# Biases and a residual as products of TensorE, key stacks of 2 KB pieces, and new loads in a two-layer transformer kernel

### Which function is being tuned?

```python
# layer 0
out = attention(heads(query) @ wq, heads(ctx) @ wk, heads(ctx) @ wv, mask)   # softmax(scores / 16)
x = layernorm(out @ w_out + b_out + query, g1, beta1)
x = layernorm(relu(x @ w_ff1 + b_ff1) @ w_ff2 + b_ff2 + x, g2, beta2)
# layer 1
h = layernorm(x, ln1_g, ln1_b);  x = x + mha(h, h, h, sa_..., tgt_mask)      # each with bq, bk, bv, bo
h = layernorm(x, ln2_g, ln2_b);  x = x + mha(h, ctx, ctx, ca_..., None)
h = layernorm(x, ln3_g, ln3_b)
return x + relu(h @ ff_w1 + ff_b1) @ ff_w2 + ff_b2
```

### What does the change do?

The sums of residual and bias on POOL go (steps rx and rs, tile res). Each bias row is split into a high and a low part (bh on ACT, bl on DVE), placed in two rows of bias_rows, and added by a product of ones with that tile (bias_product) that opens the PSUM group of v, o and ff2; in ff2 of layer 0 the residual is added by two further products of turned with the identity. y is then d + y in place; ff2 of layer 0 is not evicted at all: the statistics and lz read PSUM. The values are evicted by ACT instead of DVE. k_stack is laid out by half and then by slot, so that a row's copy goes in pieces of 2 KB. ctxT1 and xT1 are issued after the ones of the first stack, the loads are gated otherwise, rows0 and rows2 go and biases comes. The assumed costs and the priorities are new, so each engine's steps stand in a new order.

```diff
-BY_TOKEN = ("rows0", "rows1", "rows2")
-ROWS = {"rows0": ["b_res0", "g0", "be0", "b_ff0"],
-        "rows1": ["g1", "be1", "b_o1", "bv1"],
-        "rows2": ["bv2", "b_o2", "b_ff1"],
-        "turns": [f"{n}{l}" for n in ("g", "be") for l in TURNED]}
-RI = {n: i for i, n in enumerate(sum((ROWS[k] for k in BY_TOKEN), []))}
-ROWS_OF = {n: k for k in BY_TOKEN for n in ROWS[k]}
+BIASES = ["b_res0", "b_ff0", "b_o1", "b_o2", "b_ff1", "bv1", "bv2"]
+ROWS = {"rows1": ["g1", "be1"], "biases": BIASES, "turns": [f"{n}{l}" for n in ("g", "be") for l in TURNED]}
+RI = {n: i for i, n in enumerate(ROWS["rows1"])}
+HI_ROW, LO_ROW = 0, 32
...
-AFTER = {"ctx0": ("skh", 0, 0), "ctx1": ("skh", 0, 0), "w_out": ("skh", 0, 0), "mask1": ("skh", 0, 0),
-         "rows0": ("sql", 0, 1), "x0": ("sql", 0, 1), "x1": ("sql", 0, 1),
-         "ff1_00": ("sql", 0, 1), "ff1_01": ("sql", 0, 1), "ff2_0": ("sn", 0, 0, 1), "rows1": ("pv", 0, 0, 1),
+AFTER = {"ctx0": ("skh", 0, 0), "mask1": ("skh", 0, 0), "x0": ("sql", 0, 1), "w_out": ("sql", 0, 1), "ctx1": ("sql", 0, 1), "x1": ("sn", 0, 0, 1), "ff1_00": ("sn", 0, 0, 1),
+         "ff1_01": ("sn", 0, 0, 1), "ff2_0": ("sn", 0, 1, 0), "rows1": ("pv", 0, 0, 1),
          "qkv1": ("split", "ff1_01", 0, 3), "wo": ("pv", 0, 0, 3), "qkv2": ("split", "qkv1", 0, 5),
-         "rows2": ("split", "qkv1", 0, 5),
          "ff1_10": ("split", "qkv2", 0, 5), "ff1_11": ("split", "qkv2", 0, 5), "ff2_1": ("split", "ff1_11", 0, 3)}
...
-        k_stack = sb("k_stack", [P, LANES, SLOTS, HALVES, S], F32R)
+        k_stack = sb("k_stack", [P, LANES, HALVES, SLOTS, S], F32R)
...
-        res = sb("res", [P, LANES, TT, E])
+        bias_rows = sb("bias_rows", [P, len(BIASES), E], F32R)
+        bias_ones = sb("bias_ones", [P, P], F32R)
...
+        bias_raw = ff2_w[:, 0].rearrange("p k e -> p (k e)")[:, 0:len(BIASES) * E]
+        bias_high = qkv_w[:, 2:4].rearrange("p n a k e -> p (n a k e)")[:, 0:len(BIASES) * E]
...
-                        eng.dma_start(k_stack[own + r:own + HROWS:PARTS, s, :, h].bitcast(F32),
+                        eng.dma_start(k_stack[own + r:own + HROWS:PARTS, s, h].bitcast(F32),
                                       src[own:own + HROWS, part].bitcast(F32)).then_inc(k_stacked[kind, s].sem, 16)
...
-                         ("mask0", mask0_raw, dram["mask0"].partition_broadcast(MAX_ROWS)),
-                         ("ctxT1", ctxT_raw[1], dram["ctxT"][1]), ("xT1", xT(1), dram["xT"][1])]
+                         ("mask0", mask0_raw, dram["mask0"].partition_broadcast(MAX_ROWS))]
                 for n, dst, src in loads:
                     sp.dma_start(dst, src).then_inc(landed[n], 16)
 
                 sp.wait_ge(ones_row, 1)
                 set_ones(sp, 0)
+                for n, dst, src in [("ctxT1", ctxT_raw[1], dram["ctxT"][1]), ("xT1", xT(1), dram["xT"][1])]:
+                    sp.dma_start(dst, src).then_inc(landed[n], 16)
...
-                nc.gpsimd.memset(v_ones[:], 1.0)
-                nc.gpsimd.memset(minus_half[:], -0.5).then_inc(ones_set, 1)
+                nc.gpsimd.memset(minus_half[:], -0.5)
+                pool.wait_ge(k_zeroed[0], 1)
+                nc.gpsimd.memset(k_stack[:, 1].bitcast(F32), 0.0).then_inc(k_zeroed[1], 1)
+                nc.gpsimd.memset(v_ones[:], 1.0).then_inc(ones_set, 1)
                 pool.wait_ge(ones_set, 1)
-                nc.gpsimd.memset(k_stack[:, 1].bitcast(F32), 0.0).then_inc(k_zeroed[1], 1)
                 pool.wait_ge(ones_row, 1)
                 set_ones(pool, 1)
-                row_at = {k: slice(RI[ROWS[k][0]], RI[ROWS[k][-1]] + 1) for k in BY_TOKEN}
-                loads = {**{k: (row[:, row_at[k]].rearrange("p r e -> p (r e)"), dram[k].partition_broadcast(P)) for k in BY_TOKEN},
+                nc.gpsimd.memset(bias_ones[:].bitcast(F32), 1.0).then_inc(biases_cleared, 1)
+                nc.gpsimd.memset(bias_rows[:].bitcast(F32), 0.0).then_inc(biases_cleared, 1)
+                loads = {"rows1": (row[:].rearrange("p r e -> p (r e)"), dram["rows1"].partition_broadcast(P)),
...
+                        if l == "ff2_0":
+                            pool.wait_ge(biases_low, 1)
...
-                    elif kind == "rx":
-                        wait_input("pool", pool, f"x{s}", ROWS_OF["b_res0"])
-                        if s == 0:
-                            nc.gpsimd.tensor_tensor(row[:, RI["be0"]], row[:, RI["be0"]], row[:, RI["b_ff0"]], ALU.add
-                                                    ).then_inc(shifts_summed, 1)
-                        for t in range(TT):
-                            last = nc.gpsimd.tensor_tensor(res[:, s, t], x_tok[:, s, t], row[:, RI["b_res0"]], ALU.add)
-                        last.then_inc(res_ready.sem, 1)
...
-                    elif kind == "rs":
-
-                        if l < 2:
-                            pool.wait_ge(ln_done.sem, ln_done.after(("ln", l, s, TT - 1)))
-                        else:
-                            for t in range(TT):
-                                made = ("o", l - 2, s, t)
-                                pool.wait_ge(evac(made).sem, evac(made).after(made))
-                        if l == 0:
-                            pool.wait_ge(shifts_summed, 1)
-                            for t in range(TT):
-                                last = nc.gpsimd.tensor_tensor(res[:, s, t], hx[:, s, t], row[:, RI["g0"]], ALU.mult)
-                            last.then_inc(gained.sem, 1)
-                            pool.wait_ge(gained.sem, gained.after(step))
-                            src, b = res, "be0"
-                        else:
-                            src, b = y, {1: "b_o1", 3: "b_o2", 4: "b_ff1"}[l]
-                        wait_input("pool", pool, ROWS_OF[b])
-                        for t in range(TT):
-                            last = nc.gpsimd.tensor_tensor(res[:, s, t], src[:, s, t], row[:, RI[b]], ALU.add)
...
+                for at in (HI_ROW, LO_ROW):
+                    act.dma_start(bias_raw[at:at + 1], dram["biases"].rearrange("(a n) -> a n", a=1)
+                                  ).then_inc(landed["biases"], 16)
...
+                    elif kind == "bh":
+                        wait_input("act", act, "biases")
+                        act.wait_ge(biases_cleared, 2)
+                        hi, lo = (slice(at, at + 1) for at in (HI_ROW, LO_ROW))
+                        nc.scalar.activation(bias_rows[hi].rearrange("p n e -> p (n e)"), bias_raw[hi], ACT.Copy
+                                             ).then_inc(biases_high, 1)
+                        nc.scalar.activation(bias_high[lo], bias_raw[lo], ACT.Copy).then_inc(biases_high, 1)
+                    elif kind == "v":
+                        act.wait_ge(dense_full.sem, dense_full.after(step))
+                        nc.scalar.activation(v_ones[:, s, :, :, 0:HD], d.rearrange("p t (h e) -> p t h e", h=H), ACT.Copy
+                                             ).then_inc(ev, 2)
...
+                    elif kind == "bl":
+                        lo = slice(LO_ROW, LO_ROW + 1)
+                        dve.wait_ge(biases_high, 2)
+                        dve.wait_ge(biases_cleared, 2)
+                        nc.vector.tensor_tensor(bias_rows[lo].rearrange("p n e -> p (n e)"), bias_raw[lo],
+                                                bias_high[lo].bitcast(F32), ALU.subtract).then_inc(biases_low, 1)
...
-                    elif kind == "v":
-                        wait_input("dve", dve, ROWS_OF[f"bv{l}"])
-                        dve.wait_ge(dense_full.sem, dense_full.after(step))
-                        for t in range(TT):
-                            last = nc.vector.tensor_tensor(
-                                v_ones[:, s, t, :, 0:HD], d[:, t].rearrange("p (h e) -> p h e", h=H),
-                                row[:, RI[f"bv{l}"]].rearrange("p (h e) -> p h e", h=H), ALU.add)
-                        last.then_inc(ev.sem, 2)
...
-                        stream = {("o", 0): ("rx", 0, s), ("ff2", 0): ("rs", 0, s), ("o", 1): ("rs", 1, s),
-                                  ("o", 2): ("rs", 3, s), ("ff2", 1): ("rs", 4, s)}[kind, l]
-                        dve.wait_ge(res_ready.sem, res_ready.after(stream))
                         t = step[3]
-                        nc.vector.tensor_tensor(y[:, s, t], d[:, 0], res[:, s, t], ALU.add).then_inc(ev.sem, 2)
+                        if kind == "o" and l == 0:
+                            wait_input("dve", dve, f"x{s}")
+                        nc.vector.tensor_tensor(y[:, s, t], d[:, 0], y[:, s, t], ALU.add).then_inc(ev.sem, 2)
                     elif kind == "ls":
 
                         t = step[3]
                         src = (("o", 0, s, t), ("ff2", 0, s, t), ("ln", 1, s, t), ("o", 1, s, t), ("o", 2, s, t))[l]
-                        made = ln_done if l == 2 else evac(src)
+                        made = dense_full if l == 1 else ln_done if l == 2 else evac(src)
```

(144 more changed lines are left out.)

19 lines of the change are left out of this document (removed), and 68 rows, old and new, of the table BONUS.

### What did one profiled run look like?

One profiled execution on the slowest core, in us unless ns is written; L12 is line 12 of the kernel. 1 busy time (PEld: TensorE's weight loads), 2 busy tenths in 40 slices (PEclk: granted clock), 3 DMA queues, 4 the chain that ended last, 5 costly groups with the idle time before them and its releaser, 6 DMA issues.

```text
span 253.2 us, 3881 instructions; the slowest of 8 cores (248.7 to 253.2 us)
## 1 busy us (share of the span) xinstructions
PE 219.1 (87%) x1419; PEld 155.1 (61%) x1419; DVE 150.2 (59%) x324; ACT 89.6 (35%) x182; POOL 85.9 (34%) x138
## 2 busy tenths in 40 slices
PE   5639999299699979687999999969997999999995
PEld 2315565274598969335665666845775457688774
DVE  7419989526442753946658865648864895824101
ACT  5501644157132330211152354710187046530420
POOL 8734058937638386596100003010310002103000
PEclk9967999889799999977999999997999999999999
DMA  6775269452000402720830000070123000000001
GB/s 164 203 225 166 107 178 294 124 154 67 0 3 8 179 3 85 246 83 12 283 126 3 5 6 4 22 232 3 54 74 131 0 3 5 0 0 23 21 0 41
DMA packets 10897, 21.11 MB, mean 83 GB/s; under 512 B 1716, under 2 KB 5732, under 8 KB 10624
## 3 DMA queue, kind: packets, MB, share of 16 engines
q0 software_dynamic: 2896, 10.75, 14.1%
q1 hardware_dynamic: 5936, 6.70, 8.9%
q10 hardware_dynamic: 2048, 3.43, 4.0%
HBM read 10.45 MB, written 0.52 MB: 43 GB/s over the span
## 4 chain that ended last, share of the span: by engine, by line
PE 38%; issue 17%; DVE 7%; POOL 6%; DMA 3%; ACT 2%; ACTq 0%; DVEq 0%; POOLq 0%
PE dense_ps L1158 11%; PE dense_ps L1345 7%; PE score_ps L1189 5%; PE pv_ps L1366 4%; PE score_ps L1198 3%; PE score_ps L1203 3%; PE dense_ps L1326 3%; DVE m_tok L1063 3%; DMA q_stack<-qT 2%; POOL qkv_w L824 2%; DMA k_stack<-kT 1%; POOL rstd L869 1%; POOL qkv_w L822 1%; DVE hx L1147 1%; ACT hid L966 1%
## 5 line engine op out<-in xcount | busy, mean ns | idle before, releaser
L1063 DVE TENSOR_REDUCE m_tok<-score_ps 128x2 f32<-128x512 f32 x96 | 59.1, 682 | 23.1 <-PE score_ps L1198 22.9
L978 ACT ACTIVATE probs<-score_ps 128x512 f32<-128x512 f32 x96 | 49.9, 602 | 40.2 <-PE score_ps L1203 40.0
L1198 PE MATMUL score_ps<-k_stack,q_stack 128*128 128x512 f32 x96 | 45.0, 556 | 10.0 <-DMA q_stack<-qT 7.9
L1203 PE MATMUL score_ps<-q_stack,k_stack 128*128 128x256 f32 x192 | 41.4, 340 | 5.4 <-DMA q_stack<-nmT 5.1
L869 POOL TENSOR_TENSOR rstd<-vare,minus_half 128x2 f32<-128x2 f32 x10 | 7.5, 754 | 105.7 <-DVE vare L1126 105.7
L1203 PEld LDWEIGHTS score_ps<-q_stack,k_stack 128*128 128x128 f32 x192 | 31.4, 199 | 12.0 <-DMA q_stack<-nmT 6.9
L1110 DVE TENSOR_TENSOR y<-dense_ps,res 128x256 f32<-128x256 f32 x20 | 8.5, 424 | 46.1 <-PE dense_ps L1345 22.1
L1198 PEld LDWEIGHTS score_ps<-k_stack,q_stack 128*128 128x128 f32 x96 | 19.8, 213 | 17.8 <-issue 11.4
L1345 PE MATMUL dense_ps<-ff_w,hid 128*128 128x256 f32 x128 | 28.5, 380 | 0.4 <-ACT hid L966 0.4
L1158 PE MATMUL dense_ps<-hT,ff_w 128*128 128x256 f32 x192 | 25.8, 292 | 3.2 <-DVE hT L1050 2.2
L1210 PE MATMUL dense_ps<-warm_in 128*128 128x512 bf16 x73 | 26.3, 447 | 2.2 <-DVE qT L1035 1.1
(11 more groups left out here) (99 smaller groups left out, 272.8 us busy)
## 6 DMA issues: line engine op xcount, KB each, us to landing
q_stack<-qT ACTq DMA_DIRECT2D x12, 256.0 KB, 3.8
ff_w<-in_ff POOLq DMA_DIRECT2D x4, 512.0 KB, 5.8
ff_w<-in_ff POOLq DMA_DIRECT2D x2, 1024.0 KB, 8.6
k_stack<-kT SPq DMA_DIRECT2D x16, 128.0 KB, 2.5
q_stack<-qT SPq DMA_DIRECT2D x6, 256.0 KB, 4.0
ff_w<-in_qkv POOLq DMA_DIRECT2D x2, 768.0 KB, 5.9
k_stack<-ctxT SPq DMA_DIRECT2D x8, 128.0 KB, 3.8
row<-in_rows POOLq DMA_DIRECT2D x2, 512.0 KB, 9.2
```

Source lines behind the costliest of these rows:

```text
L978: nc.scalar.activation(probs[:, use % 2, 2 * kt + k::4], score_ps[:, BANK[step]], ACT.Exp, scale=HD ** -0.5).then_inc(probs_ready.sem, 1)
L1063: nc.vector.tensor_reduce(m_tok[:, s, hs, t, j::HSLOTS], score_ps[:, BANK[step]], AX.X, ALU.max).then_inc(max_taken.sem, 1)
L1198: return nc.tensor.matmul(bank_, q_stack[:, s, slot, P * t:P * t + P], k_stack[:, s, slot], start=(l != 1), stop=True)
L1203: mm = nc.tensor.matmul(bank_[:, h], k_stack[:, s, slot, h, P * kt:P * kt + P], q_stack[:, s, slot], start=(l != 1), stop=(l != 1 or h == 1))
```

### How fast was the old version?

| | |
|---|---|
| time, median of 3 runs | 264.72 us (255.53 to 266.24) |
| the profiled execution | 254.7 us |
| its span, slowest core | 253.2 us |
| spans of all cores | 248.7 to 253.2 us |
| PE / DVE / ACT / POOL busy | 219.1 / 150.2 / 89.6 / 85.9 us |
| warm_in products in PE's time (L1210, the large group) | 26.3 us |
| sums on POOL (res and row, 25 in all) | 18.1 us |
| DMA packets, under 2 KB | 10897, 5732 |

### What was expected?

PE was taken to bound the middle of the kernel (125 to 165 and 178 to 215 us), and waits the rest. From 254.7 us, 8 gained and 2.5 added gave 249.2; predicted 249 us, between 243 and 257.

### Faster or slower?

The kernel now needs 1.6% more time.

The changed kernel took 258.91 us (median of 4 runs, 258.38 to 259.80); the ratio to the kernel before is 1.0165, with a 95% interval of 1.0094 to 1.0236: slower by 1.65%, clear of the noise, but less than 2%. Runs in which the cores of one die ran at a lower clock and some per cent longer are left out of that ratio, and two of the first three of before were such, so 264.72 us is not the time to compare with. In a later comparison, the first one of the experiments, the median of the kernel before over 15 runs was 255.72 us.

The account below looks back on a forecast made before the run.

Parts of the forecast that it names:

- I take them as hidden: Bias split: three passes over 1,792 elements in a row, near 1.7 us each, assumed to add no time.
- The 2 us that the opening should give: Opening, first score product at 17.08 us: longer pieces and two loads issued later should give 2 us.
- The gain of 4 us between 84 and 125 us and of 2 us later: Without POOL's sums, splits and rstd come earlier, 4 us; later y no longer waits for res, 2 us.
- the terms of the sum without the opening: Gains of 4 us and 2 us from sums taken off POOL, against 2.5 us for PE's added products.
- Two readings under that step: That nearly all of POOL's 18.1 us of sums stand before 125 us, and that y waits for res.
- That the sums hold up the splits and the power: Before 125 us, POOL's sums delay weight splits, which keep POOL until 97.90 us, and the rstd behind; 4 us.
- The price of the bias products: 28 bias and 8 residual products on PE, 4.8 us, of which 2.5 us cannot fall into waits.
- The strongest way to the other side: Bias split and loads disturb the first softmax, new order opens holes, POOL sums off the path: 261 us; slower, chance 0.12.

Follow-up runs that it names:

- the first one of the experiments: The changed kernel with only the bias split's passes moved later in ACT's and DVE's orders; 252.54 us, ratio to the kernel before 0.9889.

### Why was the prediction wrong?

The prediction was 249 us, 243 to 257, from 254.7 for the kernel before: faster by over 2% with a chance of 0.52, within 2% with 0.36. Measured were 258.91 us, 1.65% more than before, so outside the range and the other way. The main cause is a helper at the head of ACT's order: the first maximum came 10.0 us late, and with the split of the biases moved out of the way 6.9 of them and 6.4 us of the kernel's time came back.

- **The step that failed is "I take them as hidden", of the three passes that split the biases.** Their length was right: 1.70 us twice on ACT and 2.02 on DVE, for 1.7 each. Their place was not looked at. ACT works its steps in order; the first pass stood ahead of the evictions of context and query and waited 8.43 us for POOL's memset of the bias rows, until 14.61. The first maximum came at 28.66 us for 18.64. With the split moved behind those evictions it came at 21.81, and the kernel took 252.54 us, 6.4 less. This is the main cause. By the Trainium skill, PSUM — Partial Sum Buffer, section "Engine vs sequencer instructions", the queues of ScalarE, VectorE and GpSimdE are strict FIFO; the trace agrees, as the context had landed in time (the same eviction ran at 6.44 us once the split was moved) and ran at 18.05.
- **The 2 us that the opening should give, from longer pieces and two loads issued later, were not there either.** POOL's new order of memsets cost 2.1 us of its own: 252.54 went to 250.40 us with it put back. In the changed kernel the memset of the second key stack started 2.9 us later than before (5.53 for 2.64), and a DVE cast beside it took 3.57 us for 0.83; with the split alone mended the first low key part left POOL behind all memsets, at 15.21 us, and with POOL's opening put back at 9.21. By the Trainium skill, SBUF — State Buffer, section "Who interferes with whom", a cast can take the port pair that VectorE shares with GpSimd, and whichever issues first blocks the other for its whole instruction. The trace agrees for one memset: it ran from 5.53 to 9.04 and the cast ended at 9.12. On two of the eight cores the cast was held through the next memset too and took 5.31 us, so there the block lasted longer than one instruction. With the split and these memsets both mended the first maximum came at 19.23 us, still not sooner than before. The later loads stand against the gain there: ACT waited 2.1 to 3.2 us for lane 1's context, for 0.2 to 0.8 before, with the query's eviction behind it; what that costs the kernel was not measured. Pieces of 2 KB alone, in the kernel before, gave a ratio of 1.0024 (0.9975 to 1.0074).
- **The gain of 4 us between 84 and 125 us and of 2 us later, from sums taken off POOL, was put in the wrong place.** With the opening mended the changed kernel is at 250.40 us, by its ratio of 0.9823 some 4.5 below before, against 3.5 by the terms of the sum without the opening. That the size comes near is luck, as nothing was gained in those stretches. The gain arose by 51 us: lane 0's first output product ended 3.6 us sooner, the second attention's first exponential 3.0 (123.14 for 126.13) and the last product 2.8. The hole that went was a wait for a 16 KB copy of maxima, 7.75 us from issue to use, behind loads that kept the DMA engines busy at 0.95. Two loads issued later and one power moved forward, in the kernel before with all its sums, gave a ratio of 0.9879 (0.9784 to 0.9975) for the 0.9823 (0.9783 to 0.9862) of the mended change. The intervals overlap: how much the sums are worth by themselves stays open.
- **Two readings under that step were wrong.** Of the 18.1 us of sums not "nearly all" stand before 125 us, but 12.4; 5.8 come later. And in the trace of the kernel before no wait of a y step is put down to res: they end with the product (39.4 us in 16 waits), or their end is not shown (6.7 us in 2).
- **That the sums hold up the splits and the power was not the whole mechanism.** What the runs showed beside it is that they slow DVE: a DVE product of 0.42 us took 1.99 us where it ran beside POOL's sums, in the kernel before with the two loads late and the power forward. In the kernel before itself one such product took 0.84 us; what this costs in all was not priced.
- **The price of the bias products was nearly right**: 2.5 us were allowed for them and the residual's; without the 28 bias products the kernel took 1.6 us less (250.40 to 248.81). The eight of the residual were not priced.
- **The strongest way to the other side named the bias split**, with 261 us, but laid it on the first softmax and on holes in the full stretches. Those were as full as before: 39.84 of 40.00 us from 125 to 165 us for 39.97. It was ahead of the first softmax that the split cost, and that was to be read in the kernel: the split's wait for two memsets and the place of these behind three others stand in the diff, and its place at the head of ACT's order comes out of the scheduler.

### What carries over to other kernels?

A short helper pass is costed by where its engine stands when its input is ready, not by its length: find the first step of each engine's queue and the slowest thing that it waits for. A scheduler that has no arrival time for a step puts it first, and then the whole queue waits. When a small copy on the critical path takes several times its usual time, look at the DMA share beside it before touching compute, and then at which in-order queue takes back what the mended hole gave.

### What did the runs show of the hardware?

- A DVE cast of 128x128 ended 0.08 us after a POOL memset wherever it ran beside one: it took 0.68 and 0.83 us where it began near the memset's end, 3.57 us beside a whole one and, on two of the eight cores of the changed kernel, 5.31 us beside two in a row. Two memsets of 128x4096, on DVE and on POOL at once, took 3.47 and 3.51 us, and POOL's took 3.51 also after DVE's: waiting for the other gained nothing.
- A delay of the opening nearly all arrived at the end: of 10.0 us at the first maximum, measured against before, the two moves took back 9.4 there and 8.4 at the last product.
- PE's 28 products of ones with a bias row would take 3.5 us by the 48 products of the same size that took 6.05 us in the kernel before (an estimate). Leaving them out took 2.6 us from PE's busy time and 1.6 us from the kernel: the rest fell into waits.
